# Depthwise convolution on normalised signs: two pairs of channel groups, not one, are convolved over the full row

**Profile.** How to read it: one execution, slowest core, us unless ns; L and a number is a source line. 1 busy time by engine, 2 the same in 40 slices (tenths; PEclk the granted TensorE clock), 3 DMA queues, 4 the chain that set the end, 5 groups by cost and what they waited for, 6 DMA issues and landing times.

```text
span 1268.3 us, 55641 instructions
## 1 busy us (share of the span) xinstructions
PE 891.3 (70%) x24208; PEld 861.3 (68%) x24208; DVE 1057.5 (83%) x1042; ACT 744.2 (59%) x3109; POOL 984.0 (78%) x780
## 2 busy tenths in 40 slices
PE   1377868677677777768676776767767687677773
PEld 0367768677676777768676776767667686676762
DVE  3398988989799887889989898997878978789794
ACT  5992385592838559084673828567382865718600
POOL 8297986878698786888968788886768868689594
PEclk9998978879889888887979898897878968888797
DMA  9839999999999998999999999999999999899949
GB/s 375 325 120 371 378 393 332 391 358 409 378 368 374 359 396 320 390 376 339 395 358 403 358 399 380 347 391 354 379 335 371 371 353 363 330 322 324 311 144 266
DMA packets 134903, 444.03 MB, mean 350 GB/s; under 512 B 14819, under 2 KB 29155, under 8 KB 134662
## 3 DMA queue, kind: packets, MB, share of 16 engines
q1 hardware_dynamic: 134662, 440.47, 94.0%
HBM read 234.89 MB, written 205.52 MB: 347 GB/s over the span
## 4 chain that ended last, share of the span: by engine, by line
PE 43%; POOL 19%; issue 16%; DMA 9%; DVE 7%; SPq 3%; ACT 3%; POOLq 0%; DVEq 0%; ACTq 0%
PE conv L452 38%; POOL bands L334 19%; DMA out_dram<-slots 5%; DVE flags L559 4%; DMA slots<-x_dram 4%; PE conv L461 2%; PE averages L425 2%; ACT slots L366 2%; SPq L203 2%; SPq L194 1%; DVE slots L584 1%; ACT waiting L366 1%; DVE slots L574 1%; DVE slots L577 0%; DVE slots L576 0%
## 5 line engine op out<-in xcount | busy, mean ns | idle before, releaser
L334 POOL TENSOR_TENSOR bands<-pattern,word_mask 124x672 int32<-124x672 int32 x745 | 966.4, 1337 | 238.6 <-PE conv L452 160.0
L452 PE MATMUL conv<-flags,bands 124*128 124x56 fp8e4 (+1 forms) x23040 | 797.6, 199 | 294.9 <-issue 217.9
L452 PEld LDWEIGHTS conv<-flags,bands 124*128 124x128 fp8e4 x23040 | 773.8, 104 | 318.8 <-issue 317.1
L366 ACT ACTIVATE slots<-slots 112x320 f32<-112x320 f32 (+1 forms) x1024 | 518.9, 509 | 442.2 <-DMA slots<-x_dram 442.2
L584 DVE TENSOR_TENSOR slots<-slots,conv 112x896 f32<-112x896 f32 x480 | 519.6, 1084 | 135.5 <-PE conv L452 133.2
L559 DVE TENSOR_TENSOR flags<-slots,averages 112x912 fp8e4<-112x912 f32 x480 | 521.2, 1099 | 40.6 <-PE averages L425 40.4
L366 ACT ACTIVATION_READ_ACCUMULATOR slots<-slots 112x1 f32 x1024 | 192.2, 188 | 0.0
L366 ACT ACTIVATE waiting<-waiting 112x128 f32<-112x128 f32 x512 | 149.8, 294 | 0.5
L425 PE MATMUL averages<-sums,averager 112*112 112x2 f32 (+4 forms) x384 | 65.2, 278 | 45.3 <-POOL sums L339 33.1
L366 ACT ACTIVATION_READ_ACCUMULATOR waiting<-waiting 112x1 f32 x512 | 95.8, 187 | 0.0
L425 PEld LDWEIGHTS averages<-sums,averager 112*112 112x112 f32 x384 | 59.3, 227 | 47.1 <-issue 35.1
(11 more groups left out here) (24 smaller groups left out, 32.3 us busy)
## 6 DMA issues: line engine op xcount, KB each, us to landing
out_dram<-slots SPq DMA_DIRECT2D x434, 448.0 KB, 7.6
slots<-x_dram SPq DMA_DIRECT2D x360, 512.0 KB, 7.4
waiting<-x_dram SPq DMA_DIRECT2D x60, 512.0 KB, 8.7
slots<-x_dram SPq DMA_DIRECT2D x24, 448.0 KB, 8.0
out_dram<-slots SPq DMA_DIRECT2D x28, 224.0 KB, 4.0
slots<-x_dram SPq DMA_DIRECT2D x16, 112.0 KB, 5.6
waiting<-x_dram SPq DMA_DIRECT2D x4, 448.0 KB, 13.3
slots<-kern_dram SPq DMA_DIRECT2D x1, 9.0 KB
```

Of the source, the lines that this page charges most:

```text
L334: nc.gpsimd.tensor_tensor(dst, src, msk, ALU.mult).then_inc(bands_ready, 1)
L366: nc.scalar.activation(here, here, ACT.Copy, accum_out=sums[:, part, g:g + 1]).then_inc(sums_ready, 1)
L452: product = nc.tensor.matmul(sums_to[:, lo:hi], bands[:, at:at + FULL], moving[:, lo + off:hi + off], start=dw == 1, stop=dw == 2)
```

**Timings so far.**

| what | value |
|---|---|
| median of 3 executions | 1262.59 us (1261.47 to 1268.63) |
| the profiled execution, its own time | 1270.06 us |
| its span in the profile | 1268.3 us |
| VectorE (DVE) busy | 1057.5 us, 83% |
| GpSimd (POOL) busy | 984.0 us, 78% |
| TensorE (PE) busy | 891.3 us, 70% |
| ScalarE (ACT) busy | 744.2 us, 59% |
| DMA queue 1, share of 16 engines' span | 94.0%, 440.47 MB |
| chain of waits, by engine | PE 43%, POOL 19%, issue 16%, DMA 9%, DVE 7% |

**Task.**

```python
def _gn(v, G=32, eps=1e-5):
    g = v.reshape(B_, H_, W_, G, C_ // G)
    m = jnp.mean(g, axis=(1, 2, 4), keepdims=True)
    s = jnp.var(g, axis=(1, 2, 4), keepdims=True)
    return ((g - m) / jnp.sqrt(s + eps)).reshape(v.shape)
...
xq = ste_sign(x)          # +1 or -1
kq = ste_sign(kernel)
out = conv_general_dilated(xq, rhs, window_strides=(1, 1), padding='SAME', feature_group_count=C)
...
x = x + _L0_conv_ref(_gn(x), L0_conv_kernel)
```

**Patch.** The number of pairs that are done jointly goes from 1 to 2. The pairs done apart go from 15 to 14, and the joint steps from 2 to 4 (steps 14 to 17 in place of 15 and 16). The number of steps stays 32. The order in which VectorE compares and adds (BEHIND) and the counts that the engines wait for follow from the constant.

```diff
-JOINT = 1
+JOINT = 2
 APART = PAIRS - JOINT
 JOINT_END = APART + JOINT * PAIR
 STEPS = JOINT_END + APART
```

**Predicted.** It took VectorE, GpSimd and the transfers as near their limit. About 3.4 us an image, less 1.17 us of VectorE idle time, could show 35 us in all; counting half, 18 us, gave 1280 us, range 1264 to 1299 us.

**Effect.** New time over old: 1.0248, so slower.

The changed kernel takes 1295.14 us (median of 4 executions, 1292.11 to 1299.2) against 1262.99 us for the kernel before (median of 4). The ratio is 1.0248, with a 95% interval of 1.0205 to 1.0292. The profiled execution took 1293.74 us and has a span of 1291.9 us. The profile of before came from an execution slower than these four (1270.06 us), so the two spans differ by 23.6 us where the medians differ by 32 us. A ratio leaves out executions in the slower of the two states that a program shows, and a median quoted here doesn't, so a ratio isn't always the quotient of two medians.

What follows compares the result with a forecast made beforehand.

Steps and rivals of the forecast that it cites:

- TensorE stands for two comparisons, 2.17 us: Left side, second joint pair: its flags must wait for the first pair's products, so TensorE stands two comparisons of 1.08 us.
- A joint product costs 60.8 ns, and the change saves 0.4 us an image on TensorE: TensorE's products of a pair: 3.32 us done apart, 2.92 us jointly, saving 0.4 us an image, 6 us in all.
- The joint stage ends 3.4 us later: Left side of each image: the 2.17 us stand and 1.26 us more of steps end the joint stage about 3.4 us later.
- 1.26 us: Left side: two joint steps (2.92 us) replace one step of 1.66 us, 1.26 us more.
- The right side doesn't get shorter, since GpSimd's 23 rebuilds set it: Right side: one step less gains nothing, as 23 GpSimd rebuilds start at the joint stage's end, taking 12.96 and 16.87 us.
- The whole pass moves by 3.4 us, of which VectorE's idle time absorbs 1.2 us, and the transfers hide half of the rest, 18 us in all: Whole image: 3.4 us later, VectorE's 1.17 us idle absorbs part; 2.2 us an image, 35 us in all, half counted.

**Why the prediction was right, and which of its terms were off.**

**The main cause.** The changed kernel takes 1295.14 us and not 1262.99 us because the flags of its second joint pair go into the one buffer of joint flags and can't be made until the first pair's products are done. TensorE stands idle 2.29 us for them in each of the 16 images. With a second place for these flags and nothing else of the change undone, the kernel took 1256.14 us, 0.9932 of the time before where the change has 1.0248. The stand alone, put into the kernel before, cost 2.07% (1.17% to 2.97%; 1284.67 us).

**How the stand becomes time.** It lies ahead of the left side's last additions, and this has two effects that the runs don't fully separate.

The first is on the transfers. Those additions release the left side's stores, which in turn free the room for the next right side's loads. That later stores alone cost as much is shown: with the kernel before untouched but for stores that wait some 3 us longer, the time rose to 1291.14 us, and with two joint pairs and two places for flags the same delay raised the ratio from 0.9932 to 1.0349, each against the kernel before on the same chip. From the first store of the left side to the next image's first flags it took 32.7 us in the changed kernel, 32.9 and 32.7 us in the two with the longer wait and 33.2 us with two places (35.2 us before). In the kernel before, the last of the loads issued ahead of these stores landed 5.6 us after the first store began; in the changed kernel 1.2 us after. Taken from the packets between 2 us ahead of the first store and 4 us behind it, the rate was 381 GB/s before and 242 GB/s after. That is 139 GB/s x 6 us = 0.83 MB an image, some 2 us at the 415 GB/s of a full queue (an estimate from these numbers).

The second is on the engines' own pass over both sides. It is 73.4 us with two places for the flags and 76.2 us in the changed kernel, because the left side is 2.8 us longer and the right side doesn't make up for it. The periods of the two are 74.8 and 77.1 us. So even if no load had come late, at least 76.2 - 74.8 = 1.4 us of the 2.4 us between them would have stayed. A stand in the middle of the right side, behind the stores, gave a ratio of 0.9867, no loss. It doesn't decide between the two: it was 1.31 us and not 2.29 us, and the right side grew by only 0.4 us for it, with 29.8 us of GpSimd's rebuilds running beside it.

Point by point:

- *TensorE stands for two comparisons, 2.17 us.* Right: 2.29 us, in every image.
- *A joint product costs 60.8 ns, and the change saves 0.4 us an image on TensorE.* This failed. With the stand they cost 67.8 ns, because in 11 of the 16 images the granted clock of the second pair's 48 products was 0.50 to 0.68 on average: the half level, 1.2 of 2.4 GHz, for part or all of them. They took 3.71 us on average, against 2.77 us with two places, where every image had a clock of 1.00 in them. So the stand cost about 0.9 us an image beyond its own length. The Trainium skill, "TensorE: Matmul & The Clock Gate", section "What's actually happening", has the half level follow on idle time and the full one on sustained work. This trace agrees in 11 images and shows 5 in which the same 2.29 us left the clock full.
- *The joint stage ends 3.4 us later.* Near: 3.8 us (left side 40.6 to 44.4 us). But the parts differ. The second joint pair without a stand makes the left side 1.0 us longer, not 1.26 us; the stand and the clock behind it bring the other 2.8 us.
- *The right side doesn't get shorter, since GpSimd's 23 rebuilds set it.* This failed. The rebuilds took 30 us in both kernels, yet the right side went from 34.8 to 31.8 us. In the kernel before, 15 right steps at the 2.0 us of a comparison and an addition came to as much as the rebuilds, and the last addition ended 6.1 us after the last rebuild. With 14 steps it ended 3.5 us after it. Two chains of nearly equal length were read as one. How much of the 3.0 us is the missing step stays open: with all 15 right steps the right side took 33.2 us when the stand alone was added, and 32.5 us when the stores alone came later. The kernel with two places gains here, with a right side of 31.9 us against a left side that is only 1.0 us longer than before.
- *The whole pass moves by 3.4 us, of which VectorE's idle time absorbs 1.2 us, and the transfers hide half of the rest, 18 us in all.* The medians differ by 32 us, nearly double the 18 us. The pass over both sides grew by only 0.8 us (75.4 to 76.2 us) of the 1.3 us by which the period grew. The other 0.5 us is time in which the next image waited for its loads: the transfers, taken for a shelter that hides half, added to the loss, as the 5.6 us for which loads outlasted the first store fell to 1.2 us.

So the direction held by the right cause, the stand. That the time fell in the range (1264 to 1299 us) is partly luck, as two errors had opposite signs: a right side taken as fixed, and a cover by the transfers taken as deeper than it is.

The Trainium skill, "Perfetto Trace Analysis", section "Optimization Strategy", says that the same gap coming back on the engine that should be saturated can mean that there isn't enough room for the next tile, as by too few buffers. This trace agrees on the buffers: one gap of 2.29 us an image, gone with one more place for flags. The gap was on TensorE, which is busy for only 70% of the span, while VectorE, the busiest engine at 82%, stood 32.9 / 16 = 2.1 us an image for the same place.

**What to carry to other kernels.**

When a stage that ran once in a round is made to run twice, look at every buffer that it had alone: a single one that nobody waited for becomes a wait in each round, and a free buffer of a neighbouring stage may serve. Price such a wait by what its end releases and by the slack of the stage that it lies in. A stand of 2.29 us ahead of the stores cost about 2%; one of 1.31 us behind them, beside rebuilds of 29.8 us on another engine, cost nothing. When a stand is moved to test where it hurts, check in the trace that it kept its length. For a queue that is nearly full, measure how long the last load outlives the first store: here it went from 5.6 to 1.2 us with the loss.

**What the runs showed of the hardware.**

After a stand of the same length (2.29 us), the granted clock of TensorE's next 48 products was 1.00 in 5 images and 0.50 to 0.68 in 11. In what rhythm the chip decides isn't settled by these runs.

The rate of the transfers falls by more than the empty time. Around the first stores of a left side with 1.6 us of overlap it was 216 GB/s over 4 us with a DMA share of 0.69; with the overlap gone it was 299 GB/s at a share of 0.98 right after they began, where a full queue with loads and stores moves 413 GB/s at 1.04. This isn't a matter of the start alone. In the kernel before, the last image's left side is stored with no loads left, and the rate stays low for 16 us (start and end, length, busy time of TensorE, its weight loads, VectorE, ScalarE and GpSimd, granted clock, DMA share, GB/s):

```profile
1224.00:1232.00 8.00, 6.44 (x211) 5.97 (x207) 8.00 (x9) 0.00 (x0) 8.00 (x7) 1.00 0.99 325
1232.00:1240.00 8.00, 4.67 (x146) 4.34 (x147) 8.00 (x9) 0.00 (x0) 8.00 (x7) 1.00 0.97 315
```

So stores with no loads beside them move less in the same busy time. A store moves 448 KB and nearly every load 512 KB, so the runs don't tell whether the direction or the smaller number of rows makes the difference.
